# Issuing half of the K-block copies from ScalarE's DMA queue instead of SyncE's

**Profiler page.** The page is one execution under the profiler, slowest core; times in us unless marked ns, Lnnn a source line. Parts: engine busy times, 40 slices in busy tenths (PEclk is TensorE's granted clock), DMA queues, the critical chain, the costliest instruction groups (busy, mean ns, idle before and its releaser), DMA issues. The chain is left out here.

```text
span 2129.2 us, 59309 instructions
## 1 busy us (share of the span) xinstructions
PE 1593.1 (75%) x22532; PEld 1177.9 (55%) x22532; DVE 1281.8 (60%) x3945; ACT 773.8 (36%) x1663; POOL 1155.5 (54%) x1528
## 2 busy tenths in 40 slices
PE   3486686877867868769678687681489789788887
PEld 1365565655655656657557566561265465465465
DVE  4454765756756658567466584664666566566531
ACT  1344444544544545445345443330112212212322
POOL 7244646546555556365465563350446656756665
PEclk9788898988987989889779887785699999899999
DMA  1222222332322223323222332223102302202211
GB/s 34 68 76 70 70 79 85 92 82 71 105 77 75 76 86 93 81 73 101 78 71 77 91 89 69 77 78 119 40 22 78 99 25 77 97 30 74 94 45 35
DMA packets 125027, 157.34 MB, mean 74 GB/s; under 512 B 33360, under 2 KB 99936, under 8 KB 122592
## 3 DMA queue, kind: packets, MB, share of 16 engines
q1 hardware_dynamic: 115552, 128.64, 20.4%
q0 software_dynamic: 9216, 25.18, 3.6%
HBM read 86.36 MB, written 50.59 MB: 64 GB/s over the span
## 5 line engine op out<-in xcount | busy, mean ns | idle before, releaser
L1103 POOL TENSOR_TENSOR FS<-S,frow 32x512 f32<-32x512 f32 x256 | 301.6, 1178 | 199.1 <-DVE S L1304 167.9
L1304 DVE TENSOR_TENSOR S<-s,FS 32x512 f32<-32x512 f32 x256 | 175.6, 686 | 299.6 <-PE s L626 294.8
L1765 PE MATMUL e_hp<-e_ht,e_w_sb 128*128 128x512 f32 x512 | 246.7, 623 | 3.9 <-ACT e_ht L1807 3.5
L1777 PE MATMUL e_op<-e_w_sb,e_h 128*128 128x256 f32 x1024 | 245.8, 400 | 0.0
L590 PE MATMUL ring<-bd,X 128*32 128x128 f32 x2048 | 94.7, 345 | 179.1 <-DMA bd<-inverse_d 179.0
L1110 POOL TENSOR_TENSOR rs<-ve,mhalf 128x1 f32<-128x1 f32 x192 | 105.4, 549 | 222.2 <-DVE ve L1324 210.6
L1777 PEld LDWEIGHTS e_op<-e_w_sb,e_h 128*128 128x128 f32 x1024 | 200.7, 200 | 33.8 <-issue 4.1
L1074 POOL TENSOR_TENSOR rn<-ssq,mhalf 128x32 f32<-128x32 f32 x32 | 180.2, 5630 | 23.1 <-DVE ssq L1180 23.1
L590 PEld LDWEIGHTS ring<-bd,X 128*32 128x32 f32 x2048 | 77.1, 140 | 191.2 <-DMA bd<-inverse_d 184.5
L1087 POOL TENSOR_TENSOR dec<-dec,sg 128x4 f32<-128x4 f32 (+14 forms) x240 | 59.2, 247 | 198.8 <-ACT sg L825 181.2
L1816 ACT ACTIVATE e_h<-e_hp,e_b_sb 128x512 f32<-128x512 f32 x128 | 87.8, 686 | 167.0 <-PE e_hp L1765 166.9
(11 more groups left out here) (220 smaller groups left out, 3552.3 us busy)
## 6 DMA issues: line engine op xcount, KB each, us to landing
p_d<-stage SPq DMA_DIRECT2D x16, 1024.0 KB, 5.2
PB<-p_d SPq DMA_DIRECT2D x256, 64.0 KB
e_w_sb<-in_L_ffn_w SPq DMA_DIRECT2D x16, 1024.0 KB, 7.9
xr<-in_xt SPq DMA_DIRECT2D x32, 256.0 KB, 3.4
bd<-kc SPq DMA_DIRECT2D x256, 32.0 KB, 2.0
LL<-kq SPq DMA_DIRECT2D x256, 32.0 KB, 2.0
xg<-in_xt SPq DMA_DIRECT2D x32, 256.0 KB, 3.9
inverse_d<-stage SPq DMA_DIRECT2D x16, 512.0 KB
```

What stands on the lines that cost most here:

```text
L1103: g_.tensor_tensor(FS[own, :, :], st, frow[own, m % 2, :, c].unsqueeze(2).to_broadcast([32, 32, 16]), ALU.mult).then_inc(s_fs, 1)
L1304: last = TT_(st, gn, fs, ALU.add)
L1765: last = nc.tensor.matmul(hp[n % 2][:, :], w1_sb[:, par, k, f * P:(f + 1) * P], ht[:, k, th * 512:(th + 1) * 512], start=(k == 0), stop=(k ...
L1777: last = nc.tensor.matmul(op[c % NOP][:, :], h1[:, f, c * P:(c + 1) * P], w2_sb[:, par, f, :], start=(f == 0), stop=(f == FT - 1))
```

**Old kernel.**

| what | value |
|---|---|
| median of 3 runs | 2122.97 us (2121.94 to 2123.49) |
| profiled execution, its own time / its span | 2130.92 us / 2129.2 us |
| TensorE, VectorE, GpSimd, ScalarE busy | 75%, 60%, 54%, 36% of the span |
| `bd<-kc` on SyncE | 256 DMAs of 32 KB, median 2.0 us from issue to landing |
| first and last Gram matmul (line 537) | 55.9 and 1310.4 us |

**Reference program.**

```python
k = l2norm(silu(x @ Wk)); v = silu(x @ Wv); q = silu(x @ Wq)
log_f = log_sigmoid(x @ Wf); gamma = -sigmoid(x @ Wgamma)
a = k * gamma * exp(log_f)
def step(S, inp):                       # per batch and head, 512 steps
    Sp = S * exp(gk)
    u = einsum('bhk,bhkv->bhv', a, Sp) + v
    S = Sp + einsum('bhk,bhv->bhkv', k, u)
    return S, einsum('bhk,bhkv->bhv', q, S)
out = layernorm(out * sigmoid(x @ Wg1 @ Wg2)) @ Wo
```

**Change tried.** The eight DMAs of the first head half leave SyncE's program. ScalarE issues them itself, in gap 6, between its second copy of K and the sigmoids. The conditions waited for are the same; the second head half stays on SyncE. (`on(gap, 6)` is true once per block.)

```diff
-            def load_k_blocks(m, hg):
+            def load_second_k_blocks(m):
                 sp.wait_ge(s_kd, 2 * m + 2)
                 if m:
-                    sp.wait_ge(s_ts, 4 * m - 2 + 2 * hg)
-                elif not hg:
-                    sp.wait_ge(s_zero, 5)
+                    sp.wait_ge(s_ts, 4 * m)
                 for h in range(8):
-                    sp.dma_start(bd[16 * h:16 * h + 16, hg, h, :], kc[16 * h:16 * h + 16, hg, :]).then_inc(s_kb[hg], 16)
+                    sp.dma_start(bd[16 * h:16 * h + 16, 1, h, :], kc[16 * h:16 * h + 16, 1, :]).then_inc(s_kb[1], 16)
...
-                m = on(gap, 6)
-                if m is not None:
-                    load_k_blocks(m, 0)
...
                 m = on(gap, 7)
                 if m is not None:
-                    load_k_blocks(m, 1)
+                    load_second_k_blocks(m)
...
+            def load_first_k_blocks(m):
+                act.wait_ge(s_kd, 2 * m + 2)
+                if m:
+                    act.wait_ge(s_ts, 4 * m - 2)
+                else:
+                    act.wait_ge(s_zero, 5)
+                for h in range(8):
+                    nc.scalar.dma_start(bd[16 * h:16 * h + 16, 0, h, :], kc[16 * h:16 * h + 16, 0, :]).then_inc(s_kb[0], 16)
...
                 m = on(gap, 6)
                 if m is not None:
+                    load_first_k_blocks(m)
                     sigmoids(m)
```

**Predicted.** The prediction took each block's chain through TensorE's fixed order as the bound. A Gram 0.2 us later minus 0.6 us from SyncE's relief made 0.4 us sooner in about 15 blocks, 6 us of 2123: 2117 us, range 2098 to 2142.

**Outcome.** New time over old: 1.0086, so slower.

The changed kernel takes 2143.22 us (2136.31 to 2148.16, five runs) against 2123.49 us for the kernel before: the ratio is 1.0086, interval 1.0060 to 1.0112, some 20 us slower. The profiled execution took 2143.22 us, its span 2141.5 us. The loss lies in the attention: from the first to the last Gram weight load it was 1254.3 us before and is 1273.7 us now (55.3 to 1329.0 us). What lies behind that, which the change does not touch, took 819.0 us in the profile before and 812.5 us in this one, so the two spans differ by 12.3 us only.

A forecast was written before the change was run, and what follows sets the result against it.

The forecast's parts named there:

- The last DMA is issued 4.7 us after the copies, the sigmoids and `g1` move by some 2.1 us, and the data land 0.9 us sooner.: ScalarE's eight issues, 0.589 us each, take 4.7 us; sigmoids wait until about 613.9, `g1` until 614.3; data land 0.9 us sooner.
- the strongest way to slower: On ScalarE: an issue costs 0.73 us, sigmoids end a further 1.1 us later, Gram slips 1.3 us; 2135 us; slower 0.34.
- The 0.4 us by which ScalarE was to start issuing sooner: After ScalarE's copies of K: it can start issuing the DMAs some 0.4 us sooner than SyncE did.
- From there `g1` and two solves take 2.8 us, so the Gram starts 0.2 us later and the wait for the DMAs becomes a wait for ScalarE.: On TensorE: `g1` starts at about 614.3, 2.8 us of work follows, Gram at about 617.1 instead of 616.87: +0.2 us.
- The exchange of waits: On TensorE before the first Gram: the wait for the DMAs becomes one for ScalarE; the Gram gains nothing (+0.2 us).
- All of 15 blocks change alike.: Over the attention's blocks: 0.4 us sooner in each of about 15, together 6 us of 2123.
- SyncE's relief gives back 0.6 us a block.: SyncE's full queue loses 5.9 us; the `xh` store moves up, ScalarE's 1.11 us wait shrinks, next projection gains 0.6 us a block.
- GpSimd's decay products start 5 us later, and nothing is lost.: On GpSimd: decay products start 5 us later, but VectorE reads them only at 624, so nothing is counted.

**Why the prediction was wrong.**

It forecast 2117 us, 2098 to 2142, faster by 6 us; measured were 2143.22 us against 2123.49. The main cause of the loss is that ScalarE, while it issues eight DMAs, cannot run the sigmoids that stand behind them. Their PSUM bank is the one that TensorE's gate projection (`g1`, ahead of the second solves and the first Gram of the block) needs next. TensorE waited 46.7 us for the sigmoids that it had not waited for before, and in most blocks the solves behind that wait ran at 1.2 instead of 2.4 GHz for part of their length or all of it. With all DMAs left on SyncE and ScalarE merely made to hold its sigmoids for as long, the kernel took 2141.24 us, ratio 1.0076 (1.0052 to 1.0099): the stall alone reproduces the loss. With the DMAs on ScalarE but behind the sigmoids it took 2130.93 us, ratio 1.0030 (1.0008 to 1.0051).

The steps of the prediction, one by one (the figures by block are means over blocks 2 to 14, counted from the end of ScalarE's copies of K):

- *The last DMA is issued 4.7 us after the copies, the sigmoids and `g1` move by some 2.1 us, and the data land 0.9 us sooner.* Mis-sized. An issue costs ScalarE about what it costs SyncE, as assumed, but the eight were priced at the median length of one, while a run of eight takes 5.71 us (5.73 on SyncE): there are gaps and longer issues among them. The trace of the kernel before already showed 5.86 us for eight in the block that was read. So `g1` moved from 3.1 to 6.0 us after the copies, by 2.9 us. The prediction named this pace as the strongest way to slower, with 2135 us; the pace came, and the time was longer still. The 0.4 us by which ScalarE was to start issuing sooner were a feature of the one block that was read: there SyncE began 0.46 us after the copies, in the other 15 blocks 0.03 us.
- *From there `g1` and two solves take 2.8 us, so the Gram starts 0.2 us later and the wait for the DMAs becomes a wait for ScalarE.* The exchange of waits was right: 37.4 us for the DMAs became 9.5. The step that failed is the length of the work behind it: it was taken at the clock of before. In one block TensorE waited 3.75 us and the clock then fell to 1.2 GHz for nearly all of the solves. The solves, 2.34 us before in each of blocks 2 to 15 from first weight load to last end, took up to 4.47 us; over the whole run their matmuls took 14.2 us longer. The Gram moved by 2.2 us a block (7.58 to 9.76), not 0.2. Where the solves kept the clock (blocks 5, 12 and 14) the Gram started 2.4 us after `g1`, 8.1 to 8.2 us after the copies; in the ten others 9.5 to 11.0.
- *All of 15 blocks change alike.* They did not, and the blocks tell where the time went. From one block's copies to the next's, the ten blocks whose solves ran slower took 86.26 us on average, against 84.59 for the same blocks before; the three others took 84.72, against 85.40. With only ScalarE stalled it was 86.29 against 84.80 where the clock fell (six blocks) and 84.97 against 84.75 where it did not (seven). So most of the loss goes with the lower clock. This compares blocks within traces, and the waits ahead of them were not all alike (2.5 to 3.8 us in the ten, 2.5 to 2.7 in the three); no run held the clock up behind such a wait, so the split between wait and clock is not isolated. The first two blocks were 1.3 and 3.5 us longer by themselves.
- *SyncE's relief gives back 0.6 us a block.* Something came back: of the 2.2 us only 1.4 are left at the next projection. But ScalarE's wait before it normalises `xh`, from which the 0.6 us were to come, fell from 13.7 us to 0.4 in the changed kernel, and to 1.6 where SyncE kept all its DMAs and only ScalarE stalled. A later Gram alone swallows most of that wait, so the relief had little left to give; the two kernels' times cannot be told apart, and a worth of the relief is not seen in them. That it can shorten this wait is likely all the same: 0.5 us were left with the DMAs on ScalarE behind the sigmoids, where the Gram came only 0.8 us later than before, and 7.4 us with four DMAs on each queue, where it came 1.6 us sooner.
- *GpSimd's decay products start 5 us later, and nothing is lost.* Right: made as late by themselves, they left the kernel at 2122.55 us, ratio 0.9976 (0.9959 to 0.9994).

The exchange of waits on TensorE was foreseen. Two durations in the sum were too short, the run of eight issues and the work behind the new wait, and the return counted against them was not SyncE's alone to give; that is how a loss was forecast as a gain. What the chain did have to give is shown by splitting the eight DMAs, four on each queue: the sigmoids then end 3.4 us after the copies, little more than the 3.1 us that `g1` needed anyway, TensorE waits for them 9.1 us in all, and the kernel takes 2094.21 us, ratio 0.9838 (0.9799 to 0.9876).

The Trainium skill (the page "DMA: Bandwidth & Descriptors", section "Issuing engines are not separate DMA queues") says that all issuing engines' DMAs run on the same 16 DMA engines, and that issuing from several at once saves only the time to initiate them. The traces agree that this time is saved: eight issues in a row are out in 5.7 us on either engine, and four beside four in 3.67 and 3.98 us in one block; that the 16 engines are shared, no run here tests. The page adds that this time is usually small beside the DMA itself; here the measurement decides otherwise, a median of 0.61 us for each of eight issues against 2.1 us from an issue on ScalarE to its landing (read with four DMAs on each queue).

**What to carry to other kernels.**

Issuing a DMA takes an in-order engine's time; before moving issues to a computing engine, look up what stands behind them in its order and how long the next engine can do without that. Price a run of issues by the length of such a run in the trace, not by the median of one, and read it in several blocks, not in one. Price work behind a new wait of TensorE at the clock it may have afterwards. Where two queues can issue, splitting a batch of small DMAs so that both halves are out when the consumer would ask anyway can win where moving the whole batch loses, as it did here.

**What the runs showed of the hardware.**

A wait of TensorE can cost more than its length. After 3.75 us of it in the changed kernel, and 3.55 us with only ScalarE stalled, most of the solves' matmuls that followed ran at 1.2 GHz (median 421 ns a matmul in that block against 273 ns before); after 1.04 us with the DMAs split they ran at 2.4 GHz. The length of the wait alone does not tell: in the changed kernel the solves were slowed behind waits of 2.49 and 2.56 us (blocks 4 and 2) and kept 2.4 GHz behind waits of 2.65 and 3.46 us (blocks 14 and 15). The same dip came where the wait was for the DMAs instead, with the DMAs on ScalarE behind the sigmoids: the Gram after 3.08 us of waiting took 3.65 us, against 1.98 us in the kernel before, in the block that was read.
